# Attention and a mixture-of-experts layer on one core: expert units follow each batch's mix, one shared expert is split around the routed tiles, and tokens are gathered by an inverse map

## The edit

Shared expert 0's units begin after three mixes are issued, batch by batch, and the normalising and transposing of batches 1 to 3, the logits and the routing are placed between units. Shared expert 1's first 16 units follow them, ahead of the routed tiles, and its other 16 stay behind. The scatter of tokens into zeroed slots is replaced: one-hot matrices built on VectorE and 32 small matmuls give each slot its token, and GpSimd gathers each tile's float32 rows by that index; tiles are turned in float32 and split afterwards. GELU works in place in PSUM, square roots are Newton steps on VectorE, sigmoids are written with tanh, and the weight pieces go through a ring of eight buffers (four at the end) in place of four.

```diff
+UNITS_A = 6 * KF
+UNITS_C = 2 * KF
+RT_UNITS = RU * TILES
+
+
+WORDER = [0, 1, 2, 3, 4, NE + 1, 5, 6, 7, 8]
+PIECES_ALL = len(WORDER) * NPIECE
+RING = 8
+SHORT = 4
+RING_END = 8 * NPIECE
+
+
+PIECES = [0] * KF + [2] * (4 * KF) + [1] * KF
...
-PIECES = [1, 1, 1, 1, 1, 0, 0, 0] + [2] * (B - 2) * KF + [1, 3, 3, 3, 2, 2, 2, 0]
...
-            zsrc = bass.AP(zero.tensor, zero.offset, [zero.ap[0], [0, SLOTS // P], [1, 2 * D]])
-            sp.dma_start(xslot_d.rearrange("(t p) c -> p t c", p=P), zsrc).then_inc(s.zero_out, 16)
...
-                    pool.indirect_dma_start(xslot_d, bass.IndirectOffsetOnAxis(slots[:, n, k:k + 1], 0),
-                                            xh[:, n].rearrange("p s d -> p (s d)"), None).then_inc(s.scatter_out, 16)
-
-            pool.wait_ge(s.scatter_out, 16 * 2 * NT)
+            for done in yn_out:
+                pool.wait_ge(done, 16 * (B // 2))
+            pool.wait_ge(s.gidx_ready, 1)
             pool.wait_ge(s.table_ready, 1)
-            for j, x_in in enumerate((s.xs_first0, s.xs_first1)):
-                pool.dma_start(xs[:, j], xslot_d[j * RT:(j + 1) * RT, :].rearrange("(h p) c -> p h c", p=P)).then_inc(x_in, 16)
-
-            for q, so in enumerate((s.ys_out0, s.ys_out1)):
+            for j in range(TILES):
+                if j >= RR:
+                    pool.wait_ge(s.t_done, j - RR + 1)
+                for h in range(width(j) // P):
+                    a = row_of(j) // P + h
+                    pool.indirect_dma_start(xs[:, j % RR, h, :], None, yn_d,
+                                            bass.IndirectOffsetOnAxis(gidx[:, a:a + 1], 0)).then_inc(xsin[j % RR], 16)
...
+            def inverse():
+
+                pe.wait_ge(s.hot_ready, 5)
+                for m in range(2 * NT):
+                    last = mm(ps[:, 7, 400:400 + CHUNKS], hot_row[:, m, :], hot_chunk[:, m, :], start=(m == 0), stop=(m == 2 * NT - 1))
+                last.then_inc(s.inv_done, 1)
...
+            def up(m):
+
+                b, f = batch_of(m), m % KF
+                if f == 0 and m < B * KF:
+                    pe.wait_ge(s.xt_taken, 2 * (b + 1))
+                if m % KF == 0 and m in (0, B * KF):
+                    pe.wait_ge(s.piece_low, (1 if m == 0 else 6) * NPIECE)
+                pe.wait_ge(s.hs_ready, CR + seq_of(m) + 1 - RH)
+                w = ws0 if m < B * KF else ws
                 j = 0
                 for k in range(KD):
                     for a, c in ((0, 0), (0, 1), (1, 0)):
-                        rhs = xt[:, c, k, bass.ds(i * L + blk * L, L)]
-                        last = mm(ps[:, n % RH, :], wtile(ws, a, k, f * P, P), rhs, start=(j == 0), stop=(j == 5))
+                        last = mm(ps[:, m % RH, :], wtile(w, a, k, f * P, P), xt[:, c, k, b * L:(b + 1) * L], start=(j == 0), stop=(j == 5))
...
+            mixjob(0)
+            mixjob(1)
+            mixjob(2)
+            xtpair(0, 0)
+            xtpair(0, 1)
+            for m in range(AHEAD):
+                up(m)
+            mixjob(3)
+            for m in range(UNITS_A):
+                if m + AHEAD < UNITS_A:
+                    up(m + AHEAD)
+                down(m)
+                if m in (1, 2):
+                    xtpair(1, m - 1)
+                if m in (5, 6):
+                    xtpair(2, m - 5)
+                if m in (8, 9):
+                    xtpair(3, m - 8)
+                if m == 11:
+                    logits()
+                if m == 16:
+                    totals()
+                if m == 18:
+                    places()
+                if m == 25:
+                    inverse()
+                if m in (UNITS_A - 4, UNITS_A - 3):
+                    turn(0, m - (UNITS_A - 4))
...
+            pe.wait_ge(s.piece_low, PIECES_ALL)
             for g in range(RU):
                 rup(0, 0, g, e0)
-            pe.wait_ge(s.acc_done, ACC2)
+            pe.wait_ge(s.acc_done, CR + added(UNITS_A - 1))
             routed_tiles(pe, rbody)
 
-            pe.wait_ge(s.piece_low, (NE + 2) * NPIECE)
-            pe.wait_ge(s.piece_high, (NE + 2) * NPIECE)
-            pe.wait_ge(s.yr_taken, TILES + CR)
-            shared(2)
-
+            for m in range(UNITS_A, UNITS_A + AHEAD):
+                up(m)
+            for m in range(UNITS_A, UNITS_A + UNITS_C):
+                if m + AHEAD < UNITS_A + UNITS_C:
+                    up(m + AHEAD)
+                down(m)
...
+            def gelu(ih, n, cols=UNIT):
+
+                act.wait_ge(s.h_done, n + 1 + ih)
+                act.activation(ps[:, n % RH, 0:cols], ps[:, n % RH, 0:cols], ACT.Gelu, scale=1.0 / (SC * SC)).then_inc(s.g_ready, 1)
+                act.wait_ge(s.g_ready, n + 1 + ih)
+                act.wait_ge(s.p_done, CR + n + 1 - RH + ih)
+                act.activation(hs[:, n % RH, 0, 0:cols], ps[:, n % RH, 0:cols], ACT.Copy, scale=SC).then_inc(s.hi_done, 1)
...
+                link(v.tensor_scalar(var, mv[:, t, 1], EPS, 1.0 / scale ** 2, ALU.add, ALU.mult))
+                link(v.tensor_scalar(y.bitcast(I32), var.bitcast(I32), -0.5, float(RSQRT), ALU.mult, ALU.add))
+                for step in range(4):
+                    link(v.scalar_tensor_tensor(out=z, in0=y, scalar=-0.5, in1=y, op0=ALU.mult, op1=ALU.mult))
+                    link(v.tensor_tensor(z, z, var, ALU.mult))
+                    link(v.scalar_tensor_tensor(out=y, in0=z, scalar=1.5, in1=y, op0=ALU.add, op1=ALU.mult))
...
+            def xtlow(b, j):
+
+                v.wait_ge(s.xt_high, 2 * b + j + 1)
+                n = b * TB + 2 * j
+                v.tensor_tensor(xt[:, 1, :, n * P:(n + 2) * P], ps[:, j if b == 0 else 6 + j, :].rearrange("p (k t) -> p k t", k=KD),
+                                xt[:, 0, :, n * P:(n + 2) * P], ALU.subtract).then_inc(s.xt_taken, 1)
...
+            def split(ih, n, cols=UNIT):
+
+                v.wait_ge(s.hi_done, n + 1 + ih)
+                v.scalar_tensor_tensor(out=hs[:, n % RH, 1, 0:cols], in0=ps[:, n % RH, 0:cols], scalar=SC, in1=hs[:, n % RH, 0, 0:cols],
+                                       op0=ALU.mult, op1=ALU.subtract).then_inc(s.hs_ready, 1)
...
+                link(v.tensor_tensor(hot_chunk, chunk_ramp.rearrange("p (m a) -> p m a", m=1).to_broadcast([P, 2 * NT, CHUNKS]),
+                                     chunk_f.rearrange("p (m a) -> p m a", a=1).to_broadcast([P, 2 * NT, CHUNKS]), ALU.is_equal))
+                for k in range(2):
+                    h = hot_chunk[:, k:2 * NT:2, :]
+                    i = v.tensor_tensor(h, h, token.rearrange("p (n a) -> p n a", a=1).to_broadcast([P, NT, CHUNKS]), ALU.mult)
+                i.then_inc(s.hot_ready, 1)
+
+            def hot_rows(q):
+                w = 2 * NT // 4
+                v.tensor_tensor(hot_row[:, q * w:(q + 1) * w, :], row_ramp.rearrange("p (m r) -> p m r", m=1).to_broadcast([P, w, P]),
+                                row_f[:, q * w:(q + 1) * w].rearrange("p (m r) -> p m r", r=1).to_broadcast([P, w, P]), ALU.is_equal).then_inc(s.hot_ready, 1)
+
+            def gather_rows():
+                v.wait_ge(s.inv_done, 1)
+                v.tensor_scalar(gidx[:, :], ps[:, 7, 400:400 + CHUNKS], -1.0, 0.0, ALU.add, ALU.max).then_inc(s.gidx_ready, 1)
...
+            circulant(0)
+            circulant(1)
+            for p in range(4, NPIECE):
+                low(p)
+            mixed(0)
+            norm2(0)
+            circulant(2)
+            circulant(3)
+            mixed(1)
+            xtlow(0, 0)
+            xtlow(0, 1)
+            mixed(2)
+            norm2(1)
+            split(0, 0)
+            split(0, 1)
+            mixed(3)
+            split(0, 2)
+            for m in range(UNITS_A):
+                if m % KF == KF - 1 and m < UNITS_A - 1:
+                    split(0, m + AHEAD)
+                    if m < B * KF:
+                        v.wait_ge(s.base_done, TB * (m // KF + 1))
+                    add_block(m)
+                elif m + AHEAD < UNITS_A:
+                    split(0, m + AHEAD)
+                if m == 0:
+                    norm2(2)
+                if m == 1:
+                    norm2(3)
+                if m in (2, 3):
+                    xtlow(1, m - 2)
+                if m in (6, 7):
+                    xtlow(2, m - 6)
+                if m in (9, 10):
+                    xtlow(3, m - 9)
+                if m == 12:
+                    balance()
+                if m == 13:
+                    sigmoids()
                     choose(oh1, s1v)
-                shared_block(ph, 0, 0)
-                with v.Fori(0, MORE) as i:
-                    shared_block(ph, i, 1)
-                shared_block(ph, 0, B - 1)
-
-            shared(0)
+                if m == 14:
+                    choose(oh2, s2v)
+                    both_choices()
+                if m == 17:
+                    spread_totals()
+                if m == 19:
+                    place_tokens()
+                if m == 20:
+                    choose_slots()
```

(204 more changed lines are left out.)

539 lines of the change are left out of this document (191 added, 348 removed).

## The program it belongs to

```python
# x, ctx: 4 batches x 512 tokens x 256.  First sublayer: lag attention in place of a softmax over keys
q, k, v = layernorm(x) @ Wq.T + bq, ctx @ Wk.T + bk, ctx @ Wv.T + bv      # 8 heads
corr = irfft(rfft(q) * conj(rfft(k)), n=512)          # correlation over lags
mean_value = corr.mean(heads and channels)
index = top_k(mean_value.mean(batches), 6)
w = softmax(mean_value[:, index])
agg = sum(roll(v, -index[i]) * w[:, i] for i in range(6))
x = x + tanh(g_xattn) * (agg @ Wo.T + bo)
# Second sublayer: 2 shared experts and 8 routed ones, D = 256, F = 1024
z = layernorm(x)
raw = z @ centroids.T
_, top_idx = top_k(sigmoid(raw + routing_bias), 2)
top_w = softmax(sigmoid(raw)[top_idx])
shared = sum(gelu(z @ Wfc_sh[n].T) @ Wproj_sh[n].T for n in (0, 1))
routed = sum(top_w[i] * (gelu(z @ Wfc_r[e].T) @ Wproj_r[e].T) for i, e in top_idx)
x = x + tanh(g_ffn) * (z + shared + routed)
```

## The kernel as it stood

| | |
|---|---|
| time, median of 3 runs | 551.1 us (548.72 to 551.1) |
| the profiled execution's own time | 552.34 us |
| its span in the profile | 550.6 us |
| PE (TensorE) busy | 487.1 us, 88% |
| DVE (VectorE) busy | 278.0 us, 50% |
| ACT (ScalarE) busy | 297.2 us, 54% |
| POOL (GpSimd) busy | 103.3 us, 19% |
| chain that ended last | PE 63%, DVE 18%, ACT 7%, DMA 6%, issue 4% |

### One profiled run, no edit

One profiled execution on the slowest core, in us unless ns is written; L12 is line 12 of the kernel. 1 busy time (PEld: TensorE's weight loads), 2 busy tenths in 40 slices (PEclk: granted clock), 3 DMA queues, 4 the chain that ended last, 5 costly groups with the idle time before them and its releaser, 6 DMA issues.

```text
span 550.6 us, 11783 instructions
## 1 busy us (share of the span) xinstructions
PE 487.1 (88%) x3802; PEld 369.7 (67%) x3803; DVE 278.0 (50%) x597; ACT 297.2 (54%) x555; POOL 103.3 (19%) x105
## 2 busy tenths in 40 slices
PE   6899977229889988699999999999998989999996
PEld 4557644116646655588888889888986766666664
DVE  2885969986877876562222222222222122455354
ACT  1435333768548875885555555555555455444441
POOL 2000501670057741000000000000000003634320
PEclk9999979658989999699999999999999899999999
DMA  8613098024238975631211121112111101321221
GB/s 246 222 45 110 21 312 289 19 75 118 79 106 265 287 238 194 189 117 47 69 38 38 38 76 38 38 38 68 32 46 32 38 22 49 95 88 51 84 76 39
DMA packets 39769, 56.06 MB, mean 102 GB/s; under 512 B 5044, under 2 KB 24756, under 8 KB 39736
## 3 DMA queue, kind: packets, MB, share of 16 engines
q1 hardware_dynamic: 34840, 46.55, 26.8%
q0 software_dynamic: 3232, 8.92, 5.0%
q10 hardware_dynamic: 1664, 0.15, 0.2%
HBM read 37.77 MB, written 17.84 MB: 101 GB/s over the span
## 4 chain that ended last, share of the span: by engine, by line
PE 63%; DVE 18%; ACT 7%; DMA 6%; issue 4%; ACTq 0%; DVEq 0%; SPq 0%
PE ps L672 19%; PE ps L689 19%; PE ps L606 11%; PE ps L592 10%; DMA stage<-in_W 4%; PE ps L626 2%; ACT wr L832 2%; DVE stats L966 1%; ACT xt L824 1%; DVE wr L1122 1%; PE ps L487 1%; ACT hf L866 1%; DMA wr<-in_bv 1%; DVE wr L1022 1%; DVE hs L1257 1%
## 5 line engine op out<-in xcount | busy, mean ns | idle before, releaser
L1257 DVE SCALAR_TENSOR_TENSOR hs<-hf,hs 128x512 f16<-128x512 f32 (+1 forms) x156 | 100.3, 644 | 224.5 <-ACT hs L869 224.5
L866 ACT ACTIVATE hf<-ps 128x512 f32<-128x512 f32 (+1 forms) x156 | 86.8, 556 | 100.8 <-PE ps L592 54.1
L672 PE MATMUL ps<-rt,wr 128*128 128x256 f16 (+1 forms) x1104 | 122.7, 258 | 5.2 <-issue 4.7
L869 ACT ACTIVATE hs<-hf 128x512 f16<-128x512 f32 (+1 forms) x156 | 92.2, 591 | 57.3 <-PE ps L689 54.9
L689 PE MATMUL ps<-wr,hs 128*128 x936 | 117.8, 274 | 0.0
L672 PEld LDWEIGHTS ps<-rt,wr 128*128 x1104 | 97.4, 98 | 20.4 <-issue 8.9
L606 PE MATMUL ps<-ws,hs 128*128 128x256 f16 x768 | 97.4, 278 | 4.7 <-DVE xres L1264 4.3
L689 PEld LDWEIGHTS ps<-wr,hs 128*128 128x128 f16 x936 | 89.7, 98 | 11.9
L606 PEld LDWEIGHTS ps<-ws,hs 128*128 128x128 f16 x768 | 75.6, 100 | 30.0 <-DVE xres L1264 6.1
L592 PE MATMUL ps<-xt,ws 128*128 (+1 forms) x384 | 94.8, 387 | 0.7 <-ACT stage L916 0.7
L404 POOL DMA_INDIRECT rt<-yslot_d,slots x32 | 32.9, 1028 | 284.6 <-DMA yslot_d<-stage 250.3
(11 more groups left out here) (201 smaller groups left out, 375.5 us busy)
## 6 DMA issues: line engine op xcount, KB each, us to landing
stage<-in_W SPq DMA_DIRECT2D x80, 256.0 KB, 3.1
xslot_d<-rt SPq DMA_DIRECT2D x1, 4992.0 KB, 17.9
yslot_d<-stage SPq DMA_DIRECT2D x16, 256.0 KB, 2.2
rt<-xslot_d SPq DMA_DIRECT2D x14, 256.0 KB, 2.7
wr<-in_ctxT SPq DMA_DIRECT2D x4, 512.0 KB, 9.7
xres<-in_x SPq DMA_DIRECT2D x4, 512.0 KB, 9.8
out_y<-xres SPq DMA_DIRECT2D x4, 512.0 KB, 2.9
band_d<-wr SPq DMA_DIRECT2D x4, 320.0 KB, 2.1
```

The costliest lines, as they stand in the source:

```text
L672: last = mm(ps[:, n % RH, f * cols:(f + 1) * cols], wtile(w, a, k, (FU * g + f) * P, P), xst[:, j % RR, c, k, 0:cols], start=(m == 0), sto ...
L866: act.activation(hf[:, n % RF, 0:cols], ps[:, rb, 0:cols], ACT.Gelu, scale=1.0 / (SC * SC)).then_inc(s.g_ready, 1)
L869: act.activation(hs[:, rb, 0, 0:cols], hf[:, n % RF, 0:cols], ACT.Copy, scale=SC).then_inc(s.hi_done, 1)
L1257: v.scalar_tensor_tensor(out=hs[:, n % RH, 1, 0:cols], in0=hf[:, n % RF, 0:cols], scalar=SC, in1=hs[:, n % RH, 0, 0:cols], op0=ALU.mult, o ...
```

## On the chip

The kernel now needs 0.97% more time.

The changed kernel takes 555.6 us (median of 4 runs, 554.1 to 556.3) against 550.2 us: a ratio of 1.0097, with a 95% interval of 1.0062 to 1.0132. It is slower by about 1%, where 514 us were forecast.

What follows compares the result with a forecast made beforehand. TensorE, busy 88%, bounds the kernel: units from 97 us, 126 + 8 us of work and 16 of stalls start routed tiles at about 247; 216 + 2 give 465, then 42 + 3 + 4 give 514 us, between 501 and 531.

Steps and rivals of the forecast that it cites:

- Units start at about 97 us: Start of shared expert units: can begin some 15 us after batch 0's second normalisation, which starts at 82.6 us.
- 134 us of TensorE's work until the routed tiles: Ahead of routed tiles: forty-eight units take 126 us, transposes, logits and inverse map some 8 more.
- 16 us of stalls: Ahead of routed tiles: added because VectorE will limit the units; routed tiles start at about 247 us.
- The routed stretch at 216 us: Routed tiles: cost 216 us as before, plus 2 for float32 transposes, ending at 465 us.
- 49 us behind the routed tiles: Tail: 16 units, 42 us, paced as closely by 32 gathers; 3 us until first lands, 4 for last add and store.
- The strongest counter-case: VectorE's in-order queue delays routed tiles to 285 us, gathers stretch the end: 555 us; chance 0.05 for slower by over 0.5%.
- the first `down` of shared expert 0 at 142.3 us: Kernel before, ahead of routed tiles: read as late against batch 0's second normalisation at 82.6 us, so time to win there.
- The load of scattered tokens that ends at 242.1 us: Kernel before: routed tiles come to their pace only after this load, at about 243 us.

## Looking back

### Why the prediction was wrong

It forecast 514 us, 36 less than before, and the kernel came out 1% slower. The main cause: the units moved into a stretch whose idle time they could not fill, because VectorE's in-order queue held TensorE up there. Of the idle time of TensorE between the first mix and the first routed tile, 37.8 us, the change left 32.9 us. The waits for GpSimd and ScalarE (21.8 us) went, and those for VectorE rose from 15.7 to 33.0 us. So the 16 units of shared expert 1 that moved ahead (41.7 us at 2.605 us each) lengthened that stretch by about what they saved behind the routed tiles: +41.1 against -39.2 us, with 2.6 us more ahead of the first mix and 1.5 less in the routed tiles. Taking VectorE's one-hot matrices (8.6 us) out altogether made the kernel 8.8 us faster; taking 49 us of weight subtractions off VectorE (GpSimd wrote zeros in their place) made it 12.7 us faster, in one run.

Point by point, as the forecast added it up:

- *Units start at about 97 us.* Right within 3.2: the first `up` ran at 100.2 us, 26 us earlier than before. The early start was real and was then used up.
- *134 us of TensorE's work until the routed tiles.* Measured: 152.6 us busy, so this term missed by more than any other, 18.6 us. The `up` products of the first routed tile and one group more (6.7 us) had been forgotten, and so had the fourth mix, which runs behind the first `up` (4.3 us). And the long waits were followed by matmuls at half the clock; by estimate from the starts in the timeline these cost 7 us, which the forecast put at nothing.
- *16 us of stalls.* This step failed, in how it was reasoned and not in size alone: 28.4 us were measured from the first `up` on, with the slow matmuls behind them some 35. VectorE's work was added up over the whole stretch, where it is busy 133.7 of 181 us and would seem to leave room. But the addition of a finished batch, which frees the two PSUM banks for the next batch, stands in the same in-order queue behind pieces, splits and the routing. Within a batch VectorE can fall behind unseen, since TensorE's `up` run three units (about 8 us) ahead of its `down`. At the first `down` of the next batch that lead is of no use, and TensorE pays what VectorE is behind: 5.4 us at unit 16, 11.0 us at unit 24. Between those two VectorE is busy for 29.3 of 34.3 us and TensorE for 23.3. The subtraction of batch 1's transposed tokens behind the statistics of two other batches cost 5.9 us in the same way; putting one of the statistics behind it made the kernel 3.9 us faster, some two thirds of it by matmuls that no longer ran slow behind that wait.
- *The routed stretch at 216 us.* Measured from the first routed `down`: 223.4 us before and 221.9 after. The mark in the trace before had been set behind a stall inside the first tile, two `down` groups late, so the term, 218 with 2 for transposes, was 3.9 us short.
- *49 us behind the routed tiles* (16 units, the first gather, the last store). Measured: 50.5. As foretold, GpSimd's gathers pace it: 32 of them, one every 1.26 us (0.95 and 0.30 between them) from 506 to 546 us.
- The strongest counter-case named the right mechanism, VectorE's queue delaying the routed tiles to 285 us; measured were 281. Its other half, gathers that stretch the end, did not come: the end took 50.5 us. That its 555 us met the measured time is in part luck. It was given 1 chance in 20, though the sum of VectorE's durations in that queue could have been laid beside TensorE's, batch by batch.
- Two readings of the kernel before were off, though neither is a term of the sum. The forecast had the first `down` of shared expert 0 at 142.3 us; TensorE's timeline has it at 132.2, and the chain of waits, from which 142.3 was read, shows the fourth. The load of scattered tokens that ends at 242.1 us cost TensorE 0.6 us.

What the other runs settle: with the one-hot work seven units later the time stayed at 555.0 us and the wait reappeared one batch on; with the pieces and the one-hot work spread over the batches, it was 557.7 us, with shorter waits in the middle, new ones at the last pieces, and 5.7 us more of TensorE's time for the same matmuls, at a lower granted clock. Moving VectorE's work to later units has not paid; taking work off it has, and so has one change of order near the start of the stretch. These runs show that VectorE's queue is the cause. They leave open whether its sum in each batch or over the whole stretch describes it better, and what a faster ScalarE would give, for whose copies VectorE waits 34.9 us there. With all of shared expert 1 behind the routed tiles it was 581.7 us, so in the changed kernel the units ahead do fill time; against the kernel before, the rest of the change first had to make that time. How short the stretch could become with an ideal order of the queue is open.

VectorE's price list has a large fixed part. In this trace a two-input operation from SBUF (SCALAR_TENSOR_TENSOR) on 128 elements per partition takes 292 ns and one on 512 takes 684, so some 160 ns of each belong to no element, and the routing is a chain of some 60 small ones, most of them waiting for the one before. The Trainium skill, page "VectorE: DVE Perf Modes", section "The TRN2 errata — SBUF-src ops pay a fixed extra latency per instruction", gives (N + 151) / 0.96 ns for a float32 `tensor_tensor`, by estimate 291 ns for 128 elements and 691 for 512. With 292 and 684 ns for another two-input operation, the trace is within about 1% of that.

Occupancy over the whole span pointed elsewhere: TensorE 89%, VectorE 53%, in the changed kernel. The Trainium skill, page "Perfetto Trace Analysis", section "Identifying the Most-Contended Engine", takes the engine of highest occupancy as the one to work on first, with TensorE judged by its arithmetic rate or the busy share of its weight loads (here 68%) instead of its matmuls; its section "Optimization Strategies" looks at the engines that TensorE is waiting for when it idles. The second reading agrees with this trace, where all 33.0 us of waits ahead of the routed tiles are VectorE's; the first, taken over the span, would have passed it over.

### What to carry to other kernels

Before work is laid beside a busy engine, add up each helper's queue between two points where the busy engine must have its answer, and compare that sum with the busy engine's own time; an average over the stage hides lumps, and work issued ahead helps only up to the next point where the helper must have caught up. An instruction that frees a buffer (here the addition from PSUM) should not stand behind bulk work of the same in-order queue. And when the list of waits shows a stall gone on one engine, look whether the releaser has only changed: here 21.8 us left GpSimd and ScalarE while VectorE's rose by 17.3.

### What was not expected of the hardware

The price of a wait goes past its end. After waits of 5.36, 5.87 and 10.98 us the next group of matmuls took 2.72 to 2.74 us against 1.46 or 1.47 at pace, the lower of the two clock levels (1.2 against 2.4 GHz); after 0.56 us it did not. In between, the length of the wait alone does not tell: 2.40 us were followed by a slow group (2.59 us) in the changed kernel, while 2.30 us in the run with the one-hot work later, 2.89 us in the one with the work spread over the batches, and 3.56 us in the one without the weight subtractions were followed by none (1.47 to 1.52 us). The granted clock of the changed kernel between 171.5 and 205.8 us was 0.85.

Turning a tile in float32 instead of two float16 halves cost the routed tiles nothing that shows: TensorE was busy 216.9 us in them before and 216.7 after. From start to next start, eight 128x128 transposes in float16 took 0.45 us before, and the four in float32 that replace them 0.44.
